# Layer 1's row factors: four broadcasting transfers from one partition each, in place of a bf16 split, selecting matmuls and copies

**Profiler page.** One profiled execution on the slowest core, in us unless ns is written; L12 is line 12 of the kernel. 1 busy time (PEld: TensorE's weight loads), 2 busy tenths in 40 slices (PEclk: granted clock), 3 DMA queues, 4 the chain that ended last, 5 costly groups with the idle time before them and its releaser, 6 DMA issues.

```text
span 2138.9 us, 27609 instructions
## 1 busy us (share of the span) xinstructions
PE 1992.8 (93%) x9613; PEld 1198.7 (56%) x9613; DVE 1757.4 (82%) x3346; ACT 989.6 (46%) x1265; POOL 392.0 (18%) x290
## 2 busy tenths in 40 slices
PE   4889999999999999999999999999999999999984
PEld 3765555665556556555565555566555555655521
DVE  2558889797988979798897978979798897979785
ACT  1654454544545445454545445454454544545310
POOL 2111202222021221202222120222201122120101
PEclk9999999999999999999999999999999999999987
DMA  4211112021111202121030211202111120200000
GB/s 113 71 48 50 30 58 62 21 89 31 60 40 40 79 21 79 30 69 42 20 99 21 69 31 50 69 20 89 31 60 40 38 81 21 79 10 21 1 20 20
DMA packets 168788, 102.89 MB, mean 48 GB/s; under 512 B 4799, under 2 KB 168642, under 8 KB 168642
## 3 DMA queue, kind: packets, MB, share of 16 engines
q1 hardware_dynamic: 168576, 100.94, 15.5%
q10 hardware_dynamic: 66, 0.01, 0.0%
HBM read 84.17 MB, written 16.78 MB: 47 GB/s over the span
## 4 chain that ended last, share of the span: by engine, by line
DVE 50%; PE 27%; issue 14%; ACT 2%; DMA 2%; POOL 2%; DVEq 1%; SPq 0%; POOLq 0%; ACTq 0%
DVE f_qs L1153 22%; PE f_e_ps L721 11%; PE f_n_ps L813 7%; PE f_n_ps L776 4%; DVE f_ahT_pT_lo L1090 3%; DVE f_xs L1097 2%; DVE f_ahT_pT_hi L1090 2%; DVE f_hst L1173 2%; DMA f_adj<-in_adj 2%; DVE f_y L1170 2%; DVE f_y L1166 2%; DVE f_stats L1050 2%; PE f_e_ps L727 2%; DVE f_hT_hs_lo L1058 2%; DVE f_ahT_pT_lo L1059 1%
## 5 line engine op out<-in xcount | busy, mean ns | idle before, releaser
L813 PE MATMUL f_n_ps<-f_qs,f_hb 128*65 128x512 f32 x2048 | 933.0, 596 | 30.2 <-DVE f_qs L1153 25.2
L1153 DVE SCALAR_TENSOR_TENSOR f_qs<-f_ub,f_V,f_mT 128x1024 f32<-128x1024 f32 x512 | 669.6, 1324 | 9.7 <-PE f_n_ps L813 7.5
L813 PEld LDWEIGHTS f_n_ps<-f_qs,f_hb 128*65 128x65 f32 x2048 | 267.0, 138 | 499.3 <-issue 433.0
L919 ACT ACTIVATE f_T<-f_e_ps 128x1024 f32<-128x1024 f32 x128 | 131.0, 1024 | 280.0 <-PE f_e_ps L727 280.0
L1065 DVE CUSTOM_DVE_ANT_0 f_T<-f_e_ps,f_T 128x1024 f32<-128x1024 f32 x128 | 156.2, 1221 | 113.6 <-issue 61.8
L721 PE MATMUL f_e_ps<-f_hT_hs_hi,f_ahT_pT_hi 128*128 128x512 f32 x512 | 236.3, 462 | 5.0 <-DVE f_ahT_pT_lo L1059 5.0
L1355 POOL TENSOR_TENSOR f_hrstd<-f_hvar,half 128x32 f32<-128x32 f32 x16 | 118.4, 7402 | 467.1 <-DVE f_hvar L1188 467.1
L721 PE MATMUL f_e_ps<-f_hT_hs_lo,f_ahT_pT_hi 128*128 128x512 f32 x512 | 201.8, 394 | 0.0
L721 PE MATMUL f_e_ps<-f_hT_hs_hi,f_ahT_pT_lo 128*128 128x512 f32 x512 | 201.6, 394 | 0.0
L1364 POOL TENSOR_SCALAR f_off<-f_adj 128x1024 bf16<-128x1024 uint32 x120 | 151.5, 1263 | 191.5 <-DMA f_adj<-in_adj 155.3
L1351 POOL TENSOR_TENSOR f_idle_p<-one 128x1 f32<-128x1 f32 x96 | 41.3, 430 | 780.7 <-DMA f_adj<-in_adj 780.7
(11 more groups left out here) (142 smaller groups left out, 2632.1 us busy)
## 6 DMA issues: line engine op xcount, KB each, us to landing
f_adj<-in_adj SPq DMA_DIRECT2D x120, 512.0 KB, 3.8
f_xs<-in_x SPq DMA_DIRECT2D x16, 1024.0 KB, 5.7
out<-f_y SPq DMA_DIRECT2D x16, 1024.0 KB, 4.5
f_qs<-in_adj SPq DMA_DIRECT2D x8, 512.0 KB, 6.1
wa<-in_L_gnn_W SPq DMA_DIRECT2D x4, 64.0 KB, 2.2
aT<-in_L_gnn_a SPq DMA_DIRECT2D x4, 1.0 KB, 2.2
attn_rows<-in_L_gnn_a_src ACTq DMA_DIRECT2D x1, 5.0 KB
attn_rows<-in_L_gnn_a_dst ACTq DMA_DIRECT2D x1, 5.0 KB
```

Of the source, the lines that this page charges most:

```text
L813: last = pe.matmul(n_ps[0:E + 1, half_, :], hb[:, j, h, :], qs[u % Q_RING][:, half_ * 512:(half_ + 1) * 512], start=(j == 0), stop=(j == R ...
L919: act.activation(T[:, r, :], flat(e_ps[r % 2][:]), ACT.Relu, scale=4.0).then_inc(S["pos_ready"], 1)
L1153: dve.scalar_tensor_tensor(qs[u % Q_RING][:], ub[h], V[:, j, h:h + 1], mT[p][:, j, :], ALU.max, ALU.mult)\
```

**Old kernel.**

| what | before |
|---|---|
| median of three runs | 2143.51 us (2143.34 to 2146.43) |
| profiled execution, its own time | 2140.86 us |
| its span | 2138.9 us |
| TensorE busy | 1992.8 us (93%) |
| VectorE busy | 1757.4 us (82%) |
| ScalarE busy | 989.6 us (46%) |
| GpSimd busy | 392.0 us (18%) |
| data moved by DMA | 102.89 MB, mean 48 GB/s |
| mean granted TensorE clock | 0.985 of full speed |

**Task.**

```python
h = jnp.einsum('bnd,hde->bhne', nodes_embed, W)
e_src = jnp.einsum('bhne,hte->bhtn', h, a_src)
e_dst = jnp.einsum('bhne,hte->bhtn', h, a_dst)
...
for t in range(n_types):
    mask = (node_adj == t + 1).astype(h.dtype)[:, None]
    weight = weight + mask * (e_src[:, :, t, :, None] + e_dst[:, :, t, None, :])
weight = jax.nn.leaky_relu(weight, negative_slope=0.01)
weight = jnp.where(node_adj[:, None] == 0, NEG, weight)
attention = jax.nn.softmax(weight, axis=-1)
dst = jnp.einsum('bhij,bhje->bhie', attention, h) + bias[None, :, None, :]
```

**Change tried.** The bf16 parts, the selecting matrix `pick`, the eight selecting matmuls and the four copies to `ub` are gone. TensorE transposes U as float32 as soon as it is there. ScalarE copies the 4 x 1024 result into the first four partitions of `nT`, which gets this second use, and starts four DMA transfers at once, one for each head: each reads one partition's row of 4 KB and writes it to all 128 partitions of `ub`, 512 KB. The first weights of each head wait for that head's transfer. The first head's copy to `nT` waits for all four, since it overwrites the rows that they read.

```diff
@@ constants
-        "pick": sb("pick", [3 * H, H, P], BF16),
...
@@ plain_path, buffers
-        rest, hdif = argu, argb[:].rearrange("p r h -> p (r h)")
-        parts = sb("parts", [P, R, 3, H], BF16)
-        uT = sb("uT", [3 * H, N], BF16)
+        hdif = argb[:].rearrange("p r h -> p (r h)")
...
         nT = sb("nT", [E + 1, N])
+        uT = nT[0:H, :]
...
-        u_turned = om_ps[0:3 * H, 1, :].bitcast(BF16)
-        spread_in = (n_ps, om_ps, om_ps, om_ps)
+        u_turned = om_ps[0:H, :, :]
...
@@ tensor engine
             def sum0(g, i, do1):
...
                     if do1:
-                        need(pe, S["ub_ready"], g * H)
+                        need(pe, S["ut_ready"], g)
...
             def turn_u(g):
-                need(pe, S["parts_ready"], g + 1)
-                for r in range(R):
-                    last = pe.transpose(u_turned[:, r * P:(r + 1) * P], parts[:, r, :, :].rearrange("p k h -> p (k h)"), identb[:])
+                need(pe, S["ex_ready"], g * 3 + 1)
+                for r in range(R):
+                    last = pe.transpose(u_turned[:, r // 4, (r % 4) * P:(r % 4 + 1) * P], U[:, r, :], ident[:])
                 last.then_inc(S["ut_psum"], 1)
-
-            def spread_u(g, h):
-                if h == 0:
-                    need(pe, S["ut_ready"], g + 1)
-                if h >= 2:
-                    need(pe, S["ub_ready"], g * H + h)
-                for half_ in range(2):
-                    last = pe.matmul(spread_in[h][:, half_, :], pick[:, h, :], uT[:, half_ * 512:(half_ + 1) * 512],
-                                     start=True, stop=True)
-                last.then_inc(S["ub_psum"], 1)
...
             def unit(g, u):
...
                     need(pe, S["hb_ready"], g + 1)
-                    need(pe, S["ub_ready"], g * H + 1)
+                    need(pe, S["arg_ready"], g + 1)
...
                         if r == 3:
                             turn_u(g - 1)
-                        if r == 4:
-                            spread_u(g - 1, 0)
-                            spread_u(g - 1, 1)
                         if r == 5:
-                            spread_u(g - 1, 2)
                             units(0, 2)
                         if r == 6:
-                            spread_u(g - 1, 3)
                             units(2, EARLY)
...
@@ scalar engine
             def copy_uT(g):
                 need(act, S["ut_psum"], g + 1)
-                act.activation(uT[:], u_turned, ACT.Copy).then_inc(S["ut_ready"], 1)
-
-            def copy_u(g, h):
-                need(act, S["ub_psum"], g * H + h + 1)
-                act.activation(ub[h], flat(spread_in[h][:]), ACT.Copy).then_inc(S["ub_ready"], 1)
+                act.activation(uT, flat(u_turned), ACT.Copy).then_inc(S["ut_ready"], 1)
+
+            def spread_u(g, h):
+
+                need(act, S["ut_ready"], g + 1)
+                act.dma_start(ub[h], uT[h:h + 1, :].unsqueeze(1).broadcast_to([1, P, N])).then_inc(S[f"ub{h}_in"], 16)
 
             def copy_head(g, h):
                 need(act, S["unit_done"], g * UNITS + (h + 1) * R)
                 need(act, S["head_psum"], g * H + h)
+                if h == 0:
+                    for k_ in range(H):
+                        need(act, S[f"ub{k_}_in"], (g + 1) * 16)
                 act.activation(nT[:], flat(n_ps[0:E + 1]), ACT.Copy).then_inc(S["nT_ready"], 1)
...
                         if r == 3:
                             copy_uT(g - 1)
-                        if r == 4:
-                            copy_u(g - 1, 0)
-                            copy_u(g - 1, 1)
-                        if r in (5, 6):
-                            copy_u(g - 1, r - 3)
+                            for h in range(H):
+                                spread_u(g - 1, h)
...
@@ vector engine
-            def split_u(g):
-
-                need(dve, S["ex_ready"], g * 3 + 3)
-                dve.tensor_copy(parts[:, :, 0, :], U[:]).then_inc(S["arg_step"], 1)
-                need(dve, S["arg_step"], g * 5 + 2)
-                dve.tensor_tensor(rest[:], U[:], parts[:, :, 0, :], ALU.subtract).then_inc(S["arg_step"], 1)
...
             def weigh(g, p, u):
                 h, j = u // R, u % R
                 if j == 0:
-                    need(dve, S["ub_ready"], g * H + h + 1)
+                    need(dve, S[f"ub{h}_in"], (g + 1) * 16)
```

More of the change, by code:

```diff
@@ L84, in constants @@
         "ones8": sb("ones8", [2 * H, P], F32),
-        "pick": sb("pick", [3 * H, H, P], BF16),
         "wf": sb("wf", [P, C, WF], F32),
     }
-    identb, one, half, ones8, pick, wf = (k[n] for n in ("identb", "one", "half", "ones8", "pick", "wf"))
+    identb, one, half, ones8, wf = (k[n] for n in ("identb", "one", "half", "ones8", "wf"))
     ident, aT, wa, bgb, eps = (k[n] for n in ("ident", "aT", "wa", "bgb", "eps"))
@@ L136, in _ @@
             pool.memset(ones8[:], 1.0).then_inc(filled, 1)
-            pool.memset(pick[:], 0.0).then_inc(filled, 1)
-            pool.wait_ge(filled, 8)
+            pool.wait_ge(filled, 7)
             pool.affine_select(out=ident[:], in_=ident[:], compare_op=ALU.not_equal, fill=1.0, base=0,
@@ L142, in _ @@
             pool.tensor_copy(identb[:], ident[:]).then_inc(ident_ready, 1)
[L144 to L147, removed]
         @block.tensor
@@ L160, in _ @@
             pe.wait_ge(rows_in, 48)
-            pe.wait_ge(filled, 8)
+            pe.wait_ge(filled, 7)
             flat = rows[:, :, :].rearrange("p a d -> p (a d)")
@@ L567, in plain_path @@
     x, adj = ins["x"], ins["adj"]
-    ident, identb, aT, wf, bgb, one, half, ones8, pick = (
-        k[n] for n in ("ident", "identb", "aT", "wf", "bgb", "one", "half", "ones8", "pick"))
+    ident, identb, aT, wf, bgb, one, half, ones8 = (
+        k[n] for n in ("ident", "identb", "aT", "wf", "bgb", "one", "half", "ones8"))
     with ExitStack() as ctx:
@@ L637, in plain_path @@
         S = {n: ctx.enter_context(nc.semaphore("f_" + n)) for n in (
-            "x_in adj_in first0_in first1_in first2_in first3_in out_stored "
-            "e_ready o_ready hT_psum h1T_psum pj_ready ut_psum ub_psum unit_done head_psum ends_psum tops_psum low_psum lows_psum "
-            "pos_ready h_hi_ready pT_ready p_ready h0_ready h1_ready hT_ready h1T_ready hw_ready ex_ready ut_ready ub_ready nT_ready mt_ready "
+            "x_in adj_in first0_in first1_in first2_in first3_in ub0_in ub1_in ub2_in ub3_in out_stored "
+            "e_ready o_ready hT_psum h1T_psum pj_ready ut_psum unit_done head_psum ends_psum tops_psum low_psum lows_psum "
+            "pos_ready h_hi_ready pT_ready p_ready h0_ready h1_ready hT_ready h1T_ready hw_ready ex_ready ut_ready nT_ready mt_ready "
             "t_ready one_ready pT_lo_ready h_lo_ready low_ready low1_ready bias_ready x1_ready x1_step ln1_step st0_ready st1_ready "
-            "var0_ready var1_ready hve_ready sh0_ready sh1_ready ahT_ready ends_ready top_ready tops_ready arg_ready parts_ready "
+            "var0_ready var1_ready hve_ready sh0_ready sh1_ready ahT_ready ends_ready top_ready tops_ready arg_ready "
             "q_ready head_step head_done y_ready tail_step yn_ready arg_step ln_step worst_ready good_step hbias_ready hb_ready xb_ready "
@@ L1123, in arguments @@
                 dve.tensor_tensor(argu[:], hw[:, :, D:D + H], highest_d, ALU.add).then_inc(S["arg_step"], 1)
-                need(dve, S["arg_step"], g * 5 + 1)
+                need(dve, S["arg_step"], g + 1)
                 dve.tensor_scalar(argb[:], argb[:], -CAP, None, ALU.max)
@@ L1249, in one_pass @@
                     leaky(g, 2)
-                if do1:
-                    split_u(g - 1)
                 if do0:
```

**After the run.** Slower: a run takes 37.4% more time than it did.

| what | before | after |
|---|---|---|
| median | 2144.97 us (2143.34 to 2148.89, 4 runs) | 2948.68 us (2946.47 to 2951.72, 4 runs) |
| ratio | | 1.3744, 95% interval 1.372 to 1.3768: slower |
| span of the profiled execution | 2138.9 us | 2949.9 us |
| TensorE, VectorE, ScalarE busy | 93%, 82%, 46% | 69%, 59%, 32% |
| mean granted TensorE clock | 0.985 | 0.849 |

The kernel loses 2948.68 - 2144.97 = 803.7 us, 50.2 us for each of the sixteen graphs. Of VectorE's and ScalarE's busy time some went, as meant (VectorE 1757.4 to 1747.4 us, ScalarE 989.6 to 930.5 us); what grew is idle time, and TensorE's busy time a little (1992.8 to 2027.3 us).

A forecast was written before the change was run, and what follows sets the result against it. The prediction took slow one-row transfers, delaying the first head's copy on ScalarE, to bound each pass: 54 us a pass, 16 x 54 = 864 us, less some 20 us saved, gives about 2990 us, range 2840 to 3240.

The forecast's parts named there:

- the two waits: After the row copy: VectorE's first weights wait 17 us, and the first head's copy slips from 939.26 to about 994 us.
- How slow: Transfers from one SBUF row: a sixteenth of 347 GB/s gives 24 us each; 20 to 22 us each were taken.
- The wait before the first head's copy: ScalarE's copy overwriting the rows needs all four transfers; it and the exponentials behind slip 54 us a pass, 864 us.
- The step that failed: where the first part is lost: At VectorE's start on a pass's weights: the first weights wait 17 us for the first transfer, landing near 931 us.
- The saving: TensorE's dropped selecting matmuls win at most 38 us; float32 transposes give some back, leaving some 20 us saved.

**Why the prediction was right about the time and wrong about one of the two waits.**

**The cause.** The four transfers of a pass each read one row of SBUF 128 times, and one row delivers only about 27 GB/s: in one pass in the middle of the run they landed 22.4 to 79.7 us after the first issue, 19.1 us apart, where a load of the same 512 KB over 128 partitions lands in 3.6 us. With nothing changed but the source, to 128 rows of SBUF, they landed in 2.9 to 6.7 us and the kernel took 2168.9 us; with the source in HBM, still one row read 128 times, it took 2139.0 us; the changed kernel took 2948.7 us and the one before 2145.0 us. So the form of the transfers, their queue and their number are not to blame; the one SBUF row as a source is, whether the row itself or its port sets the rate.

**How slow.** The prediction assumed that one row supplies a sixteenth of the 347 GB/s of the busiest slice before, which would leave 24 us for each transfer, and took 20 to 22 us. No row before showed such a share, so that it came out near (27.4 GB/s are a thirteenth) was in part luck. It was 19.1 us: the last transfer landed 79.7 us after the first issue and not 84. The Trainium skill, page "SBUF — State Buffer", section "Door 1: The DMA port swizzle", gives partitions 0 to 3 a common port with 27.2 GB/s. The measured 27.4 GB/s agrees with that rate; whether it belongs to the row or to the port that several rows share was not told apart: the four rows of a run always lay in neighbouring partitions. In partitions 96 to 99 they were as slow (21.6 to 77.5 us from each one's own issue) as in 0 to 3 (21.5 to 78.3 us).

**The wait before the first head's copy.** The prediction said that this copy, which overwrites the rows and so needs all four transfers, would slip by 54 us a pass and take ScalarE's exponentials with it. It slipped by 50.0 us: it came 30.8 us after the row copy before and 80.8 us after it with the change, and 16 x 50.0 = 800 us are nearly all of the measured 803.7 us. The rest of a pass took as long as before (1427.6 and 1424.6 us over fifteen passes, from this copy to the next row copy). This step held, and it alone fixes the sum, whatever the time is lost on before that point. The 4 us a pass that the slip was put too high are 64 us; they were partly made up by a saving of 20 us that did not show, so that 2990 us were predicted and 2948.7 us measured.

**The step that failed: where the first part is lost.** The prediction had VectorE's first weights wait 17 us for the first transfer. That hardly happened (two waits, 27.2 us in 2950). In its place ScalarE was held by its own issues, which the prediction had put at nothing: in one pass two transfers went out within 1.2 us, the third issue took 11.75 us and the fourth 17.61 us; over the run the hold was 434.4 us, and the score tiles behind them in ScalarE's order came 30 us late, by when the first transfer had landed. The 17 us were real but hidden. When SyncE issued the transfers they came to light (17.1 us for the first weights, 32.0 us for the head's copy), and the time stayed at 2944.0 us.

**The saving.** The prediction put 20 us on TensorE's dropped matmuls. With fast transfers in their place, read from HBM, one run gained 2145.9 - 2139.0 = 6.8 us, hardly more than the 5.6 us over which the runs before spread. Eight selecting matmuls of some 0.39 us each were removed in a pass, but the float32 transposes take longer than the bf16 ones (0.28 us for one and not 0.22 us), and of the chain of work that ended last in the kernel before only 27% lay on TensorE, 50% on VectorE.

**The lower clock is not an extra cost that can be seen.** In the two holes of that pass TensorE was granted 0.66 and 0.70 of its clock on the mean, that is partly 1.2 and partly 2.4 GHz, after it had run out of work; before the change it had 1.00, all 2.4 GHz, from 909 to 994 us. The mean matmul of the weights grew from 596 to 628 ns. But the stretch from the first head's copy to the next row copy, which holds most of these matmuls, took no longer than before (1424.6 us over fifteen passes, and 1427.6 before), and the two holes on ScalarE (434.4 and 412.3 us) already sum to more than the 803.7 us lost. So nothing is left to be explained by the clock.

**Placement does not mend it.** A separate place for the rows, so that the head's copy waits for no transfer, gave back 163 us (2785.7 us): TensorE then stopped twelve times for 129.7 us inside a run of matmuls that waits for no engine, and ScalarE's hold grew by 29.4 us. That the stops are instructions held up behind the slow transfers fits the DMA records, but stays open. Such a place together with SyncE as issuer took 2829.4 us, since VectorE then waited 23.3 us a pass for the output store that stood behind the transfers. With only two of the four transfers from an SBUF row the kernel took 2665.9 us. The 33.9 us a pass for which ScalarE was then held at the issues account for the 32.4 us a pass that were lost.

**What to carry to other kernels.**

A broadcast by DMA out of SBUF cost here what its source side could deliver: cost it by the rows of SBUF that it reads, not by the bytes that it writes. One row of SBUF to 128 partitions ran at 27.4 GB/s here, the same row form from HBM landed in 6.6 us, and selecting matmuls with four copies of 1.02 us had done the work in the shadow of other engines (taking them out was worth 7 us at most). Where slow transfers can't be avoided, look for a hold of the engine that issues them and of everything that uses the DMA engines meanwhile (stores, loads), before moving the issue to another engine: with the last landing on the path the sum of the waits stayed the same.

**What the hardware showed that had not been expected.**

- An engine that issued DMAs was held when the transfers ahead were slow. In one pass the third and fourth issue took 11.75 and 17.61 us, the first two together 1.13 us; two issues of transfers from HBM, behind two from an SBUF row, took 32.96 us. With fast sources throughout, four issues held ScalarE for 1.8 to 3.6 us.
- DMA engines can be busy 95% of the time and move 27 GB/s. A packet from one row took 2.01 us on average and from 128 rows 0.146 us, so the share of busy DMA engines says nothing of bytes.
- Other traffic hardly moved beside the slow transfers: 0.01 MB of input loads in 12 us, then 0.66 MB in the 2.7 us after them. With ScalarE issuing the transfers, the output store landed in 18.0 us in the median and not in 4.5 us.
